# Last routing step on GpSimd, indirect writes in pairs, eight row buffers in the first stage, expert loops written out

## What was changed

Four things change. (1) In the second routing the step `slots` (from a row's place to its slot number) is done by GpSimd in the first step of a batch rather than by VectorE in the second, and the four indirect writes are issued two and two in the fifth and sixth steps instead of together in the second. (2) The first routing has eight row buffers; four of them lie in `arena`, which is free there. Each zeroing descriptor of the first slots covers four rows instead of two, and the small loads go behind the first quarter of `x` instead of behind all of it. (3) GpSimd's ends of stage no longer drain. (4) The hardware loops of the first routing and of both expert parts are written out.

```diff
+RING = 8
-        sidx = sb("sidx", [P, RB, GT], U32)
+        sidx = sb("sidx", [P, RING, GT], U32)
+        ring = [stage[:, k, :, 0:RESID] for k in range(RB)] + [
+            arena[:, 0, HEADS * LAT + k * GT * RESID:HEADS * LAT + (k + 1) * GT * RESID].rearrange(
+                "p (t w) -> p t w", w=RESID) for k in range(RING - RB)]
...
-        def stage_end(eng, k):
-
-            eng.drain().then_inc(s_stage, 1)
+        def stage_end(eng, k, drained=False):
+
+            if drained:
+                eng.sem_inc(s_stage, 1)
+            else:
+                eng.drain().then_inc(s_stage, 1)
             eng.wait_ge(s_stage, N_STAGE * k)
...
-            for dst, src in early:
-                sp.dma_start(dst, src).then_inc(s_early, 16)
+                if q == 0:
+                    for dst, src in early:
+                        sp.dma_start(dst, src).then_inc(s_early, 16)
...
-            zero(ffn[0].slots[0:SLOTS, :], 2, SLOTS, s_zeroed[0])
+            zero(ffn[0].slots[0:SLOTS, :], 4, SLOTS, s_zeroed[0])
...
+            def slots(n, buf):
+
+                f, group, g = ffn[1], slice(n * GT, (n + 1) * GT), nc.gpsimd
+
+                def then(ins):
+                    ins.then_inc(f.slot, 1)
+                    done[0] += 1
+                    pool.wait_ge(f.slot, n * 5 + done[0])
+
+                done = [0]
+                pool.wait_ge(f.place, n * 4 + 4)
+                g.tensor_scalar(kept[:, :], place1[:, :], float(CAP + 1), None, ALU.is_lt)
+                then(g.tensor_tensor(slot[:, :], place1[:, :], base[:, :], ALU.add))
+                then(g.tensor_scalar(slot[:, :], slot[:, :], -1.0, None, ALU.add))
+                g.tensor_tensor(inv[:, :], kept[:, :], inv[:, :], ALU.mult)
+                then(g.tensor_tensor(away[:, :], slot[:, :], spare[:, group], ALU.subtract))
+                g.tensor_scalar(stage[:, buf, :, WEIGHT], inv[:, :], 0.5, None, ALU.mult)
+                then(g.tensor_tensor(away[:, :], away[:, :], kept[:, :], ALU.mult))
+                then(g.tensor_tensor(away[:, :], away[:, :], spare[:, group], ALU.add))
+                g.tensor_copy(sidx[:, buf, :], away[:, :]).then_inc(f.routed, 1)
...
-                with pool.Fori(0, EXP // 2) as i:
+                for i in range(EXP // 2):
...
-            with pool.Fori(0, GROUPS // RB) as i:
-                for u in range(RB):
-                    scatter(f, i * RB + u, u)
+            for n in range(GROUPS):
+                scatter(f, n, n % RING)
             pool.wait_ge(s_zeroed_y, 16 * GROUPS)
             store_rows(f)
-            stage_end(pool, 1)
+            stage_end(pool, 1, drained=True)
...
-                if c == 1 and b > 1:
-                    scatter(f, b - 2, b % 2 * 2)
+                if c == 0 and b > 1:
+                    slots(b - 2, b % 2 * 2)
+                if c in (4, 5) and b > 1:
+                    scatter(f, b - 2, b % 2 * 2, range(c % 4 * 2, c % 4 * 2 + 2))
                 if c == 2 and b < BATCH - 1:
                     l_rsqrt(b + 1)
+            slots(BATCH - 2, BATCH % 2 * 2)
             scatter(f, BATCH - 2, BATCH % 2 * 2)
             rsqrt(BATCH - 1)
+            slots(BATCH - 1, (BATCH - 1) % 2 * 2)
             scatter(f, BATCH - 1, (BATCH - 1) % 2 * 2)
-            stage_end(pool, 2)
+            stage_end(pool, 2, drained=True)
...
+            for n in range(GROUPS):
                 if n >= 2:
                     exps_of_logits(f, n - 2)
-                rows(n, n)
+                if n % (GROUPS // XQ) == 0:
+                    act.wait_ge(f.rs, n // (GROUPS // XQ) + 1)
+                if n >= RING:
+
+                    act.wait_ge(f.scat[n % RING], 16 * GT * (n // RING))
+                rows(n, n % RING)
                 transposed(f, n, n % 2)
...
-                if c == 1 and b > 1:
-                    slots(f, b - 2, b % 2 * 2)
```

More of the change, by code:

```diff
@@ L116, in macaron_kernel @@
         oidx = sb("oidx", [P, 2, XT], U32)
-        zeros = sb("zeros", [P, 2 * RW])
+        zeros = sb("zeros", [P, 4 * RESID])
         stage = sb("stage", [P, RB, GT, RW])
@@ L187, in __init__ @@
                 self.routed = s("routed")
-                self.scat = [s(f"scat{k}") for k in range(RB)]
+                self.slot = s("slot")
+                self.scat = [s(f"scat{k}") for k in range(RING if r == 0 else RB)]
                 self.w1 = [s("w1_0"), s("w1_1")]
@@ L305, in ffn_dma @@
                     sp.wait_ge(f.scat[par], 16 * GT * k)
-                with sp.Fori(0, EXP // 2) as i:
+                for i in range(EXP // 2):
                     for par in range(2):
@@ L328, in _ @@
             sp.wait_ge(s_wvo_mm, PAIRS)
-            ffn_dma(ffn[0], [(par, GROUPS // RB) for par in range(RB)], ffn[1])
+            ffn_dma(ffn[0], [(par, GROUPS // RING) for par in range(RING)], ffn[1])
             def load_y(n):
@@ L419, in l_rsqrt, with scatter @@
                 g.tensor_tensor(shift2[:, :], ratio[:, :], shift[:, 1, :], ALU.mult).then_inc(l_rs, 1)
-            def scatter(f, n, par):
+            def scatter(f, n, par, tiles=range(GT)):
                 if f.width == RW:
@@ L427, in scatter @@
                     alone(pool)
-                for j in range(GT):
+                for j in tiles:
                     nc.gpsimd.indirect_dma_start(
                         f.slots, bass.IndirectOffsetOnAxis(ap=sidx[:, par, j:j + 1], axis=0),
-                        stage[:, par, j, 0:f.width], None).then_inc(f.scat[par], 16)
+                        (ring[par] if f.width == RESID else stage[:, par])[:, j, 0:f.width], None
+                        ).then_inc(f.scat[par], 16)
             def store_rows(f):
-                with pool.Fori(0, EXP // 2) as i:
+                for i in range(EXP // 2):
                     for par in range(2):
@@ L568, in experts @@
             def experts(f):
-                with act.Fori(0, EXP // 2) as i:
+                for i in range(EXP // 2):
                     for par in range(2):
@@ L659, in rows @@
                     t = bass.ds(n * GT + j, 1)
-                    last = act.activation(stage[:, u, j, 0:D], xt(n, j), ACT.Identity, bias=shift1[:, t],
+                    last = act.activation(ring[u][:, j, 0:D], xt(n, j), ACT.Identity, bias=shift1[:, t],
                                           scale=rst1[:, t])
                 last.then_inc(f.row, 1)
-            assert RB == GROUPS // XQ
-            act.wait_ge(f.rs, 1)
-            for n in range(RB):
+            for n in range(GROUPS):
                 if n >= 2:
                     exps_of_logits(f, n - 2)
-                rows(n, n)
-                transposed(f, n, n % 2)
[L672 to L682, removed]
+                if n % (GROUPS // XQ) == 0:
[3 more added lines that the diff above has]
+                rows(n, n % RING)
+                transposed(f, n, n % 2)
             for n in range(GROUPS - 2, GROUPS):
@@ L715, in rows_T @@
                 for j in range(GT):
-                    last = pe.transpose(ps[:, bank, j * P:(j + 1) * P], stage[:, par, j, 0:D], ident[:, :])
+                    row = (ring[par] if f.width == RESID else stage[:, par])[:, j, 0:D]
+                    last = pe.transpose(ps[:, bank, j * P:(j + 1) * P], row, ident[:, :])
                 last.then_inc(f.xn_T, 1)
@@ L777, in rows @@
                     last.then_inc(f.y, 1)
-                with pe.Fori(0, EXP // 2) as i:
+                for i in range(EXP // 2):
                     n = 2 * len(CHUNKS)
@@ L959, in _ @@
             f = ffn[0]
[L963 to L967, removed]
+            for n in range(GROUPS):
                 if n >= 2:
                     count(f, n - 2, 4)
[L970 to L975, removed]
+                rows_T(f, n, n % RING, n % 2)
+                gate(f, n, n % 2, 2 + n % 2)
             for n in range(GROUPS - 2, GROUPS):
@@ L1067, in hots, with numbered @@
                                 ).then_inc(f.hot, 1)
+            def numbered(f, buf):
+                return ring[buf] if f.width == RESID else stage[:, buf]
             def choose(f, n, bank):
@@ L1073, in choose, with placing @@
                 hots(f, n)
+            def placing(f):
+                return 8 if f.width == RESID else 4
             def weights(f, n, buf):
                 dve.wait_ge(f.exped, n + 1)
-                after(f.place, n * 8 + 1, V.tensor_reduce(total[:, :], rb[:, :, :], AX, ALU.add))
+                after(f.place, n * placing(f) + 1, V.tensor_reduce(total[:, :], rb[:, :, :], AX, ALU.add))
                 V.reciprocal(inv[:, :], total[:, :])
-                V.tensor_scalar(stage[:, buf, :, ROW], spare[:, bass.ds(n * GT, GT)], float(1 - SLOTS), None, ALU.add)
+                V.tensor_scalar(numbered(f, buf)[:, :, ROW], spare[:, bass.ds(n * GT, GT)], float(1 - SLOTS), None, ALU.add)
             def counted(f, n, bank):
                 dve.wait_ge(f.count, n + 1)
-                after(f.place, n * 8 + 2, V.tensor_tensor(
```

(15 more changed lines are left out.)

## The program it belongs to

```python
x = x + 0.5 * moe(layernorm(x))
x = x + attn(layernorm(x))          # 16 heads of 64, 512 keys, rotary, softmax
x = x + 0.5 * moe(layernorm(x))

def moe(h):                         # 8 experts, top 1, capacity 1280 rows each
    logits = h @ gate_w.T + gate_b
    idx, top_prob = argmax(probs), max(probs)        # probs = softmax(logits)
    pos = running count of the tokens that chose the same expert, minus 1
    keep = pos < capacity
    buf[idx, pos] = h where keep
    eout = relu(buf @ w1 + b1) @ w2 + b2
    return eout[idx, pos] * (top_prob * keep)
```

## Where the time went without the edit

| what | before |
|---|---|
| median time, us | 2539.68 |
| the profiled execution's own time, us | 2541.8 |
| its span, us | 2540.0 |
| mean granted clock of TensorE | 0.974 of full speed |
| busy: PE / VectorE / ScalarE / GpSimd | 2310.2 / 1634.5 / 1435.4 / 1357.5 us |
| share of the chain that ended last: PE | 85% |
| indirect writes of the two routings (L429) | 128, median 0.96 us each, 2.8 us from issue to landing |
| first routing / first expert part | about 0 to 128 us / 128 to 300 us |
| attention / second expert part | about 300 to 2360 us / 2360 to 2540 us |

### Its profile

One profiled execution on the slowest core, in us unless ns is written; L12 is line 12 of the kernel. 1 busy time (PEld: TensorE's weight loads), 2 busy tenths in 40 slices (PEclk: granted clock), 3 DMA queues, 4 the chain that ended last, 5 costly groups with the idle time before them and its releaser, 6 DMA issues.

```text
span 2540.0 us, 44118 instructions
## 1 busy us (share of the span) xinstructions
PE 2310.2 (91%) x15008; PEld 1473.2 (58%) x15008; DVE 1634.5 (64%) x3172; ACT 1435.4 (57%) x3465; POOL 1357.5 (53%) x1302
## 2 busy tenths in 40 slices
PE   3499579999999999999999999999999999997797
PEld 3467445665656565656655565565655555554575
DVE  6534246667676767676777776777777767665343
ACT  3322146666666666666666676666666666664221
POOL 5735445546464646564646565656564646453344
PEclk9999879999999999999999999999999999998898
DMA  7354211111111111111111111111111111110432
GB/s 229 113 180 155 69 54 51 42 52 52 52 51 53 52 51 51 51 51 51 51 51 51 53 57 55 47 55 47 55 47 55 46 55 47 51 47 30 134 121 70
DMA packets 101906, 170.30 MB, mean 67 GB/s; under 512 B 17360, under 2 KB 40272, under 8 KB 101392
## 3 DMA queue, kind: packets, MB, share of 16 engines
q1 hardware_dynamic: 91472, 144.59, 17.7%
q0 software_dynamic: 10240, 23.22, 2.6%
HBM read 36.38 MB, written 47.48 MB: 33 GB/s over the span
## 4 chain that ended last, share of the span: by engine, by line
PE 85%; ACT 3%; issue 3%; DVE 3%; DMA 2%; POOL 2%; SPq 1%; POOLq 0%; DVEq 0%; ACTq 0%
PE ps L842 19%; PE ps L855 19%; PE ps L870 19%; PE ps L831 6%; PE ps L762 6%; PE ps L775 6%; PE ps L891 4%; PE ps L883 2%; POOL slot_rows L429 1%; ACT xh L548 1%; PE ps L723 1%; DVE arena L1203 1%; ACT xa L540 1%; PE ps L750 1%; DMA slot_rows<-zeros 1%
## 5 line engine op out<-in xcount | busy, mean ns | idle before, releaser
L597 ACT ACTIVATE probs<-ps,negmax 128x512 f32<-128x512 f32 x1024 | 696.6, 688 | 309.2 <-DVE negmax L1196 308.8
L1196 DVE TENSOR_REDUCE negmax<-ps 128x2 f32<-128x1024 f32 x512 | 625.3, 1221 | 107.8 <-PE ps L842 95.6
L451 POOL TENSOR_TENSOR qk<-rope_t,rope 128x512 f32<-128x512 f32 x256 | 327.9, 1281 | 628.5 <-ACT rope_t L590 628.5
L1203 DVE COPY arena<-ps 128x512 f32<-128x512 f32 x512 | 351.9, 687 | 425.9 <-PE ps L855 425.9
L842 PE MATMUL ps<-qk 64*128 64x512 f32 x2048 | 585.4, 649 | 8.0 <-POOL qk L459 8.0
L855 PEld LDWEIGHTS ps<-ident,probs 128*128 128x128 f32 x4096 | 455.5, 142 | 221.6 <-issue 198.8
L855 PE MATMUL ps<-ident,probs 128*128 128x128 f32 x4096 | 551.4, 278 | 32.9 <-issue 31.4
L870 PE MATMUL ps<-arena,ckv 128*64 128x256 f32 x4096 | 498.8, 385 | 5.0 <-ACT arena L605 4.0
L870 PEld LDWEIGHTS ps<-arena,ckv 128*64 128x64 f32 x4096 | 271.6, 137 | 314.3 <-issue 185.2
L455 POOL TENSOR_TENSOR rope_t<-rope_t,rope 128x512 f32<-128x512 f32 x256 | 327.4, 1279 | 166.3 <-DMA rope_t<-rope_t 166.3
L605 ACT COPY arena<-ps 128x512 f32<-128x512 f32 x512 | 300.1, 586 | 174.8 <-PE ps L855 174.8
(11 more groups left out here) (114 smaller groups left out, 2061.3 us busy)
## 6 DMA issues: line engine op xcount, KB each, us to landing
rope_t<-rope_t SPq DMA_DIRECT2D x512, 128.0 KB, 2.0
stack<-parts SPq DMA_DIRECT2D x64, 256.0 KB, 4.3
slot_rows<-zeros SPq DMA_DIRECT2D x8, 1290.0 KB, 8.3
arena<-slot_rows SPq DMA_DIRECT2D x16, 516.0 KB, 5.3
slot_rows<-zeros SPq DMA_DIRECT2D x1, 5200.0 KB, 18.5
arena<-slot_rows SPq DMA_DIRECT2D x16, 260.0 KB, 4.7
expert_rows<-zeros SPq DMA_DIRECT2D x16, 256.0 KB
w1s<-in_w SPq DMA_DIRECT2D x16, 256.0 KB, 4.1
```

The costliest lines, as they stand in the source:

```text
L451: nc.gpsimd.tensor_tensor(qk[:, par, z, :], rope_t[:, z, :], rope[:, 2 * z, :], ALU.mult).then_inc(a_cos, 1)
L597: act.activation(probs[:, v % 2 * 2 + h, :], ps[:, S_BANK + v % 2 * 2 + h, :], ACT.Exp, bias=negmax[:, v % 2, h:h + 1], accum_out=den[:, p ...
L1196: nc.vector.tensor_reduce(negmax[:, v % 2, :], ps[:, S_BANK + v % 2 * 2:S_BANK + v % 2 * 2 + 2, :], AX, ALU.max, negate=True).then_inc(a_m ...
L1203: nc.vector.tensor_copy(pT[:, par, 1, :, v * P:(v + 1) * P], ps[:, T_BANK + 1, :].rearrange("p (c q) -> p c q", c=GT)).then_inc(a_pTb, 1)
```

## Expected

The prediction took GpSimd's indirect writes to bound the first routing and TensorE to pace the attention. Its terms, 6.5 + 1 - 1 + 5.1 + 2 + 1 = 14.6 us less, gave 2525 us, between 2515 and 2533 us.

## Timing with the edit

Faster: a run takes 2.4% less time than it did.

The changed kernel takes 2481.43 us (median of four runs, 2479.43 to 2481.98); the kernel before, timed beside it, 2540.76 us. The ratio is 0.9763, 95% interval 0.9746 to 0.978: 59 us less, four times what was forecast. The span of the profiled run fell from 2540.0 to 2480.2 us.

A forecast was written before the change was run, and what follows sets the result against it.

The forecast's parts named there:

- The main cause: Inside the attention: of the 31.4 us that TensorE's stall of 2.4 us in 13 batches takes, 2 us would be gained.
- The step that failed: Inside the attention: TensorE sets the pace and VectorE's seven small operations in a batch are off the chain; no size given.
- First routing, 6.5 us from the gaps and 1 us from a sooner start: GpSimd's indirect writes: eight buffers remove 6.5 us of gaps; larger zeroing descriptors let the first write leave 1 us sooner.
- The clock before the experts, 1 us lost: Before the expert part: TensorE's longer idle may cost 1 us of clock.
- First stage end, 5.1 us: First end of stage: 5.13 us with nothing visible waited for, taken for GpSimd's drain; removing it gains 5.1 us.
- Second stage end, even: Second end of stage: dropping the drain gains 2.4 us, `slots` on GpSimd costs 2.4 us, so it comes out even.
- Loops written out, 1 us at most: First routing and both expert parts: writing out the hardware loops gives 1 us at most.
- Slower through collisions: Attention: halved writes and GpSimd's operations hold VectorE up 1.3 us in each of 14 batches, costing 18 us; slower 0.03.

## Afterwards

### Why the prediction was right in direction and wrong in size

**The main cause, which the prediction put at 2 us.** 46 of the 59 us come from seven small VectorE operations in each of 14 batches of the attention. They stood beside GpSimd's rotation (operations of 128x512, 1.27 us each), and four of the seven lasted until the GpSimd operation beside them ended: medians of 0.93, 1.13, 1.12 and 1.19 us for 128x4 elements, against 0.15 to 0.17 with GpSimd idle. They delayed VectorE's copy of TensorE's transposes out of their bank by 3.2 us, and TensorE stalled, for 2.5 us or a little more in 11 of the 13 batches with a stall. Behind nine of the 13 stalls it then worked at the lower clock (granted clock 0.52 in the batch read), which cost another 1.6 us each; why it fell there and not behind the other four is open. With this step alone moved to GpSimd the old kernel took 2498.4 us instead of 2545.5; put back on VectorE in the new kernel, 2522.2 instead of 2481.4; and kept on VectorE but moved to where GpSimd is idle, in the old kernel, 2496.4. The Trainium skill, in "SBUF — State Buffer", section "Who interferes with whom", says that a VectorE operation in a two-port mode, or one with two inputs in SBUF beside a GpSimd operation that reads SBUF, shares a pair of ports with GpSimd, and that the operation issued second blocks fully until the first is done; the trace agrees, with ends that coincide within 0.03 us. Which of the two routes each of the four took is not separated by any run.

**The step that failed** was "VectorE's seven small operations in a batch are not on the chain". It was read in one batch, around 1230 us, which is the only one of the 14 from the third on without a stall: a transfer for the rotation had left GpSimd idle for 2.30 us there, and most of the small operations slipped through; even so one of them lasted 1.28 us. The view of waits held the answer: 31.4 us in 13 waits, one in nearly each batch. The prediction saw it and named a late VectorE step beside GpSimd's busy stretch, but put 2 us on it, since ScalarE's normalising stood in the chain of another step. It also placed that stretch behind the indirect writes; with the writes moved elsewhere and the step back on VectorE the stall was there all the same (30.4 us in 13 waits). And it took the stall alone as the price; the slower clock behind nine of the stalls makes 46 us out of 31.4.

**First routing, 6.5 us from the gaps and 1 us from a sooner start.** Right in size: 7.4 us. The writes ran without a gap, one in 1.26 us but for two, and that gave the 6.5 us. In all three traces with four row buffers GpSimd ran dry twice (2.5 to 2.6 and 4.2 to 4.6 us), in none of the three with eight; the eight buffers came together with the written-out loops and the earlier loads, and no run parts them. The sooner start gave 0.2 us in this trace. The pair of slow writes at 116 to 121 us (1.38 and 2.73 us) did not go: it moved to 93 to 97 us (1.56 and 2.02 us), which is 0.5 us less. In both traces it stands beside VectorE's large conversion of the weights, at 116.4 to 120.0 us before and 92.8 to 96.4 us after, and so it does in the other four; that the conversion slows the two writes is likely by this and was not tried.

**The clock before the experts, 1 us lost.** The size was half of that here, and the reason another. TensorE's first eight products of the expert part took 6.74 us instead of 6.21: each took about 1.06 us up to 131.1 us (137.3 before), and 0.59 from there on. The trace's record of the clock begins at that very time, at full clock, so the 1.00 that the profile shows for the stretch before is no reading of it. With the same 28.5 us of idleness before them the eight products took 5.7 us in the two other traces with eight buffers, and 5.4 and 5.6 us behind 12.8 us of idleness in two with four. So the time depends on when the clock rose, and these traces show no loss from the longer idleness.

**First stage end, 5.1 us.** Right: the chain's nameless 5.13 us were GpSimd's drain. With the drains back in the changed kernel the same place shows 6.27 us. Of it 4.3 us arrived, as the expert part itself became 0.8 us longer, 0.5 of it in those first eight products.

**Second stage end, even.** From the attention's last evacuation on it gained 2.6 us. The drain was worth 3.9 us rather than 2.4: without it SyncE went on 6.7 us after the first of the last four writes had started, with the drains back 10.6. The slot step on GpSimd cost 1.2 us there instead of twice that, because the first of the two groups was ready before the layernorm of the last one needed GpSimd (its writes ended at 2279.6 us, the variance came at 2280.2). But that was so only since the attention's last step had come 1.7 us late. Counted from the evacuation of the last step but one, the last four writes began 29.6 us later in the kernel before and 31.8 us later both with the slot step alone on GpSimd and in the changed kernel with its drains back: 2.2 us for the slot step, near the 2.4 forecast. In the changed kernel it was 32.4 us.

**Loops written out, 1 us at most.** No gain is to be seen: from its first transpose to the landing behind it the first expert part took 171.9 to 172.9 us in three traces with the loops written out and 171.3 to 172.1 us in three with hardware loops. This part has not been run by itself.

**Slower through collisions** was the strongest way to the other side. GpSimd's nine operations, in the first step of a batch, run undisturbed at 0.19 to 0.23 us each. One step of the attention alone grew by more than 0.3 us, the very last, from 12.8 to 14.5 us. In it 16 of TensorE's products took 3.61 us at a granted clock of 0.53, behind two waits of 1.15 and 0.94 us; with the drains back, and nothing else changed, they took 1.95 us at 1.00 behind the same two waits, and the step 12.8 us. With the slot step on VectorE at the earlier place they took 3.51 us at 0.54. So it was the clock and not a collision; why it fell behind those waits in two of the six traces is open.

### What to carry to other kernels

An operation that takes several times its usual duration beside another engine's is likely held up by it, whatever its size: compare a group's smallest and median duration (0.16 and 1.13 us here), and set its end beside the ends of the other engine. Look for another place before another engine: moving the seven operations by half a step, into GpSimd's idle time, gained as much as handing them to GpSimd (2496.4 and 2498.4 us from 2545.5). And when a wait is counted 13 times in 14 periods, read the chain in a period that has it, and price it by the difference of the periods, not by the wait alone.

### What the runs showed of the hardware

- VectorE operations of 128x4 elements lasted 0.92 to 1.28 us beside GpSimd operations of 1.27 us, and ended with them; the rotation's own operations kept their 1.25 to 1.29 us.
- After a stall of 2.54 us TensorE's granted clock was 0.52 over the next 3.5 us: eight transposes and eight products cost 1.6 us more. The clock did not fall behind every such stall: of the 11 of 2.5 to 2.9 us in the kernel before it fell behind eight, and behind three of 2.5 us it stayed at 1.00; it fell behind one of 1.91 us too.
- A drain of GpSimd cost 5.0 to 5.1 us (three traces with hardware loops) and 6.3 us (one with the loops written out) when its indirect writes had all landed; behind four fresh ones it held the end of the stage 3.9 us longer than their landing did.
- Two indirect writes of GpSimd lasted 1.4 to 1.9 and 2.0 to 2.7 us, instead of 0.96, in each of the six traces, beside VectorE's conversion of the weights (operations of 1.2 to 1.3 and 2.3 us), and moved with it by 23 us.
- Doubling the size of the zeroing descriptors did not speed that fill: 21.5 to 21.8 us to landing in three traces instead of 18.5 to 18.6 in three, beside a different order of the small loads.
